# The last eight experts on three accumulators, and the closing sum in eight pieces

### What is the reference?

```python
x = x + _L0_attn_ref(_layernorm(x), ...)
x = x + _L0_xattn_ref(_layernorm(x), ctx_1024, ctx_1024, ...)
x = x + _L0_ffn_ref(_layernorm(x), ...)

# in _L0_ffn_ref: T = 4096 tokens, TOPK = 8, NUM_EXPERTS = 64, CAPACITY = 160
buf = jnp.zeros((NUM_EXPERTS, CAPACITY, H), x.dtype).at[se, rank].set(x[st], mode='drop')
h = jnp.einsum('ech,efh->ecf', buf, expert_w1)
x1, x2 = jnp.split(h, 2, axis=-1)
out = jnp.einsum('ecf,ehf->ech', x1 * jax.nn.silu(x2), expert_w2)
y = out[se, jnp.clip(rank, 0, CAPACITY - 1)]
y = jnp.where(valid[:, None], y * sw[:, None].astype(y.dtype), 0.0)
combined = jnp.zeros((T, H), x.dtype).at[st].add(y)
return (shared_out + combined).reshape(B, S, H)
```

### Which lines change?

The last two quads, 14 and 15, use accumulators 0, 1, 2, 0 and 1, 2, 0, 1 for their experts. So accumulator 3 is complete behind quad 13 and is loaded alone while work goes on; 0, 1 and 2 are loaded behind the last add. The waits of the adds in both quads follow the new owners: in quad 14 the add of chunk 3 waits for chunks 0 and 1 of its own quad; in quad 15 the add of chunk 3 does so, and that of chunk 2 waits for chunks 3 and 4 of quad 14. All pieces are half as wide (512 columns, 256 KB), eight for each accumulator, and VectorE makes three adds for each piece, in the order of the pieces.

```diff
--- before.py
+++ after.py
@@ -56,14 +56,14 @@
 QUADS, CHUNKS, ACCS = EXPERTS // 4, 5, 4
 WRING, QRING, YRING = 6, 2, 3
 SECOND = TOKENS + SPARE
-PART = 8 * DIM
+PART, PARTS = 4 * DIM, 8
 
 
 C_ID, C_MASK, C_TRI, C_BASE = 0, P, 2 * P, 3 * P
 C_COS = C_BASE + EXPERTS
 C_SIN = C_COS + 2 * SEQ
 C_OFF = C_SIN + 2 * SEQ
-C_OWN = C_OFF + 2 * CHUNKS
+C_OWN = C_OFF + 3 * CHUNKS
 C_END = C_OWN + CHUNKS * 4
 
 
@@ -83,7 +83,8 @@
     c[:, C_BASE:C_BASE + EXPERTS] = np.arange(EXPERTS) * CAP + 1
     owner = (np.arange(CHUNKS)[None] * P + np.arange(P)[:, None]) // CAP
     c[:, C_OFF:C_OFF + CHUNKS] = owner * SECOND
-    c[:, C_OFF + CHUNKS:C_OWN] = owner % 2 * SECOND
+    for n, accs in enumerate(((0, 1, 2, 0), (1, 2, 0, 1))):
+        c[:, C_OFF + (n + 1) * CHUNKS:C_OFF + (n + 2) * CHUNKS] = np.take(accs, owner) * SECOND
     c[:, C_OWN:C_END] = (owner[:, :, None] == np.arange(4)).reshape(P, CHUNKS * 4)
     return c
 
@@ -235,7 +236,7 @@
 
         EWT = sb("EWT", [P, WRING, EW])
         er = sb("er", [P, QRING, CHUNKS, ROW])
-        offs = sb("offs", [P, 2, CHUNKS], I32)
+        offs = sb("offs", [P, 3, CHUNKS], I32)
         tok4 = sb("tok4", [P, YRING, CHUNKS], I32)
         own4 = sb("own4", [P, CHUNKS, 4])
         gate4 = sb("gate4", [P, YRING, CHUNKS])
@@ -247,12 +248,12 @@
 
         KTf = KT[:, :, :].rearrange("p a b -> p (a b)")
         Vf = V[:, :, :, :].rearrange("p a b c -> p (a b c)")
-        parts = [[(x3T, n) for n in range(4)], [(pe2f, 0), (pe2f, 1), (pe2f, 2), (pTf, 0)],
-                 [(pTf, 1), (pTf, 2), (KTf, 0), (KTf, 1)], [(KTf, 2), (Vf, 0), (Vf, 1), (Vf, 2)]]
+        places = [(x3T, 8), (pe2f, 6), (pTf, 6), (KTf, 6), (Vf, 6)]
+        parts = [(home, n) for home, count in places for n in range(count)]
 
         def part(acc, j):
 
-            home, n = parts[acc][j]
+            home, n = parts[PARTS * acc + j]
             return home[:, n * PART:(n + 1) * PART]
 
         ps = es.enter_context(nc.psum_tensor("ps", [P, 8, BANK], F32))
@@ -357,8 +358,8 @@
         e_add = [sem(f"e_add{c}") for c in range(CHUNKS)]
         e_own = sem("e_own")
         s_off = sem("s_off")
-        f_early = [sem(f"f_early{j}") for j in range(4)]
-        f_late = [sem(f"f_late{j}") for j in range(4)]
+        f_early = [sem(f"f_early{j}") for j in range(PARTS)]
+        f_late = [sem(f"f_late{j}") for j in range(PARTS)]
         f_pair = sem("f_pair")
         f_sum = sem("f_sum")
         f_out = sem("f_out")
@@ -468,21 +469,20 @@
 
             for p in range(2):
                 sp.wait_ge(d_st[p], 16 * (TOKENS // BANK // 2))
-            for c in (2, 3, 4):
-                sp.wait_ge(e_add[c], 16 * (QUADS - 1))
-            for j in range(4):
-                load_part(2, j, f_early)
+            for c in (3, 4):
+                sp.wait_ge(e_add[c], 16 * (QUADS - 2))
+            for j in range(PARTS):
                 load_part(3, j, f_early)
             for c in range(CHUNKS):
                 sp.wait_ge(e_add[c], 16 * QUADS)
-            for j in range(4):
-                load_part(0, j, f_late)
-                load_part(1, j, f_late)
+            for j in range(PARTS):
+                for acc in range(3):
+                    load_part(acc, j, f_late)
             final = out[0:TOKENS, :].rearrange("(p r) c -> p (r c)", p=P)
-            for j in range(4):
+            for j in range(PARTS):
                 sp.wait_ge(f_sum, j + 1)
                 sp.dma_start(final[:, j * PART:(j + 1) * PART], part(0, j)).then_inc(f_out, 16)
-            sp.wait_ge(f_out, 64)
+            sp.wait_ge(f_out, 16 * PARTS)
 
 
         @block.gpsimd
@@ -563,18 +563,25 @@
             pool.wait_ge(s_acc, 16)
             for p in range(2):
                 pool.wait_ge(d_st[p], 16 * (TOKENS // BANK // 2))
-            for q in range(QUADS - 1):
+            for q in range(QUADS - 2):
                 add(q, 0, (0, q), (1, q))
                 add(q, 1, (2, q))
                 add(q, 2, (3, q))
                 add(q, 3, (4, q))
                 add(q, 4)
 
-            q = QUADS - 1
+            q = QUADS - 2
             add(q, 0, (0, q), (1, q))
             add(q, 1, (2, q))
-            add(q, 2, (0, q + 1), (1, q + 1))
-            add(q, 3, (2, q + 1))
+            add(q, 2, (3, q))
+            add(q, 3, (0, q + 1), (1, q + 1))
+            add(q, 4)
+
+            q = QUADS - 1
+            add(q, 0, (1, q), (2, q))
+            add(q, 1, (2, q), (3, q))
+            add(q, 2, (3, q), (4, q))
+            add(q, 3, (0, q + 1), (1, q + 1))
             add(q, 4)
 
 
@@ -1335,19 +1342,17 @@
                     for c in range(CHUNKS):
                         wait(dve, e_add[c], 16 * (q - YRING + 1))
                     dve.tensor_tensor(tok4[:, q % YRING, :], rows_q[:, :, ROW - 1].bitcast(I32),
-                                      offs[:, int(q == QUADS - 1), :], ALU.add)
+                                      offs[:, max(0, q - QUADS + 3), :], ALU.add)
                     dve.wait_ge(e_own, q + 1)
                     dve.tensor_reduce(gate4[:, q % YRING, :], own4[:, :, :], AX.X, ALU.add).then_inc(e_row, 1)
 
 
-            for j in range(4):
-                dve.wait_ge(f_early[j], 32)
+            for j in range(PARTS):
+                dve.wait_ge(f_late[j], 48)
+                dve.tensor_tensor(part(0, j), part(0, j), part(1, j), ALU.add).then_inc(f_pair, 1)
+                dve.wait_ge(f_early[j], 16)
                 dve.tensor_tensor(part(2, j), part(2, j), part(3, j), ALU.add).then_inc(f_pair, 1)
-            dve.wait_ge(f_pair, 4)
-            for j in range(4):
-                dve.wait_ge(f_late[j], 32)
-                dve.tensor_tensor(part(0, j), part(0, j), part(1, j), ALU.add).then_inc(f_pair, 1)
-                dve.wait_ge(f_pair, 5 + j)
+                dve.wait_ge(f_pair, 2 * j + 2)
                 dve.tensor_tensor(part(0, j), part(0, j), part(2, j), ALU.add).then_inc(f_sum, 1)
```

### What did one profiled run look like?

How to read it: one execution, slowest core, us unless ns; L and a number is a source line. 1 busy time by engine, 2 the same in 40 slices (tenths; PEclk the granted TensorE clock), 3 DMA queues, 4 the chain that set the end, 5 groups by cost and what they waited for, 6 DMA issues and landing times.

```text
span 645.0 us, 12003 instructions
## 1 busy us (share of the span) xinstructions
PE 568.4 (88%) x3796; PEld 481.5 (75%) x3796; DVE 402.1 (62%) x1721; ACT 301.3 (47%) x810; POOL 408.3 (63%) x392
## 2 busy tenths in 40 slices
PE   4997999999997868999999799999999999999500
PEld 3885777888786755788887466679999999999400
DVE  3896788888987896688878643334444444444326
ACT  2654566666564543666665422224444444444100
POOL 3762047777777777757777777715667677677430
PEclk9999999999998997999999999999999999999855
DMA  8998246666555910333343001139999999999659
GB/s 255 310 217 162 76 131 194 192 188 185 152 161 181 318 45 7 106 107 115 114 159 141 1 18 34 33 111 261 285 299 282 299 295 297 282 308 246 156 160 370
DMA packets 97013, 116.99 MB, mean 181 GB/s; under 512 B 13905, under 2 KB 81810, under 8 KB 96952
## 3 DMA queue, kind: packets, MB, share of 16 engines
q1 hardware_dynamic: 73144, 102.97, 51.4%
q0 software_dynamic: 23808, 13.26, 12.2%
HBM read 84.24 MB, written 49.26 MB: 207 GB/s over the span
## 4 chain that ended last, share of the span: by engine, by line
PE 64%; POOL 11%; DVE 8%; issue 6%; DMA 5%; ACT 3%; SPq 1%; POOLq 0%; DVEq 0%
PE ps L809 16%; PE ps L678 12%; PE ps L704 12%; POOL slots L543 10%; PE ps L819 8%; PE ps L698 6%; DMA out<-yr,tok 2%; PE ps L602 2%; DMA pT<-out 1%; PE ps L799 1%; PE ps L827 1%; DVE rsn L1010 1%; PE ps L628 1%; ACT xn L884 1%; DMA bo_all<-bo 1%
## 5 line engine op out<-in xcount | busy, mean ns | idle before, releaser
L543 POOL DMA_INDIRECT slots<-rows,idx x256 | 250.8, 980 | 103.4 <-issue 76.5
L557 POOL DMA_INDIRECT out<-yr,tok x80 | 124.9, 1561 | 77.5 <-issue 33.5
L809 PE MATMUL ps<-xeT,EWT 128*128 128x160 f32 x768 | 115.0, 299 | 0.4 <-ACT xeT L968 0.4
L809 PEld LDWEIGHTS ps<-xeT,EWT 128*128 128x128 f32 x768 | 106.3, 190 | 0.6 <-ACT xeT L968 0.6
L678 PE MATMUL ps<-KT,q2T 128*128 128x512 f32 (+1 forms) x256 | 103.9, 530 | 0.1
L704 PE MATMUL ps<-V,pT 128*128 128x128 f32 (+1 forms) x832 | 98.2, 275 | 0.0
L704 PEld LDWEIGHTS ps<-V,pT 128*128 128x128 f32 (+1 forms) x832 | 95.4, 192 | 0.0
L1316 DVE TENSOR_TENSOR g<-sil,ps 128x480 f32<-128x480 f32 x64 | 41.9, 655 | 77.5 <-PE ps L809 60.3
L929 ACT ACTIVATE pT<-ps 128x512 f32<-128x512 f32 (+1 forms) x128 | 59.0, 515 | 25.2 <-PE ps L698 23.7
L678 PEld LDWEIGHTS ps<-KT,q2T 128*128 128x128 f32 x256 | 44.6, 194 | 32.7 <-issue 32.7
L947 ACT ACTIVATE pe<-ps,nmx 128x1024 f32<-128x1024 f32 x64 | 59.1, 928 | 15.5 <-DVE nmx L1234 15.2
(11 more groups left out here) (156 smaller groups left out, 908.6 us busy)
## 6 DMA issues: line engine op xcount, KB each, us to landing
EWT<-ew SPq DMA_DIRECT2D x64, 576.0 KB, 5.4
KT<-ctxT SPq DMA_DIRECT2D x16, 800.5 KB
V<-ctxN SPq DMA_DIRECT2D x16, 768.0 KB
slots<-blank SPq DMA_DIRECT2D x2, 3860.0 KB, 33.2
er<-slots SPq DMA_DIRECT2D x16, 482.5 KB, 6.0
out<-zero SPq DMA_DIRECT2D x1, 6464.0 KB, 27.4
slots<-rows,idx POOLq DMA_INDIRECT x256, 2.1
out<-pe SPq DMA_DIRECT2D x8, 256.0 KB, 2.3
```

The source lines that it names most:

```text
L543: pool.indirect_dma_start(slots, bass.IndirectOffsetOnAxis(ap=idx[:, r, k:k + 1], axis=0), rows[:, r, :], None, bounds_check=last_slot, oo ...
L557: pool.indirect_dma_start(out, bass.IndirectOffsetOnAxis(ap=tok4[:, q % YRING, c:c + 1], axis=0), yr[:, q % YRING, c, :], None, bounds_che ...
L809: last = mm(ps[:, bank + p, j * CAP:(j + 1) * CAP], EWT[:, e % WRING, f0 + j * P:f0 + (j + 1) * P], xeT[:, (e // 4) % 2, at:at + CAP], sta ...
```

### What were the times without the change?

| what | value |
|---|---|
| median of 3 runs (lowest to highest) | 647.78 us (647.0 to 648.62) |
| profiled execution, its own time | 646.85 us |
| its span | 645.0 us |
| granted TensorE clock, mean | 0.961 |
| busy PE, DVE, ACT, POOL | 88%, 62%, 47%, 63% |
| chain that ended last, by engine | PE 64%, POOL 11%, DVE 8%, issue 6%, DMA 5%, ACT 3% |
| adds, `out<-yr,tok` (L557) | 80, mean 1561 ns of GpSimd each |

### What happened to the run time?

About level: a run takes 0.45% less time than it did.

The changed kernel took 644.91 us (median of 8 runs, 642.5 to 646.35) against 647.65 us; the ratio is 0.9955, 95% interval 0.9941 to 0.9969, so it is faster by 0.45%, 2.7 us. A later repeat, again beside the kernel before, gave 0.9950 (0.9929 to 0.9970).

A forecast was written before the change was run, and what follows sets the result against it. Bound by the last quad's scatter-adds waiting for one another, then the closing sum's transfers, not arithmetic: 9.5 us gained less 4.8 us lost gives 4.7 us gained, so 643.1 us, between 640.0 and 648.0 us.

The forecast's parts named there:

- The last quad's adds: 9.5 us gained: Quad 15's scatter-adds: fewer early-load bytes shorten their waits, so the last landing comes at 616.5 us instead of 626.0.
- The early load holds up the fourth add of quad 14 by 2 us: Quad 14: its fourth add waits for chunk 1 beside the early loads and may start 2 us later.
- The rival: Early loads hold up quad 14's chunk 1 for 9.5 us, later adds move 3 us; sum 3 us slower; about 649 us.
- The further 2.1 MB cost 5.2 us, and 2 KB rows another 1 us: Closing sum: reads 6.3 MB instead of 4.2, 5.2 us more at 406 GB/s; 2 KB row pieces may add 1 us.
- VectorE just keeps up: Closing sum: VectorE's three half-size adds, about 1.9 us a piece, just keep up with the transfers.
- Smaller pieces save 1.4 us at the end: Behind the last landing: two adds and a store took 5.5 us; smaller pieces save about 1.4 us.

### Why was the prediction right in direction, with a gain too large by 1.9 us?

The forecast was 643.1 us, 4.7 us under the median of 647.78 us; measured were 644.91 us, 2.7 us (2.74) under the 647.65 us beside it. The direction held, and the range of 640.0 to 648.0 us held the time. **The main cause of the measured gain:** the last quad's adds no longer wait 8.73 and 2.92 us for landings, because the early loads are nearly through when they start: in the 5 us window in which most of these adds run (610 to 615 us) the DMA engines moved 32 GB/s, where they moved 380 GB/s before and the add that the others waited for was still on its way. The last add landed and the late loads began 9.6 and 10.4 us behind the start of VectorE's last scaling in two profiles of the changed kernel, and 20.1 and 18.6 us behind it in two of the kernel before. **The main cause of its being so small:** two thirds of those 9.3 us are given back in the closing sum, the stretch from the first late load to the end, which went from 18.9 and 19.3 us to 25.3 and 25.6 us because a third accumulator has to be read when nothing else is left to do.

Step by step:

- *The last quad's adds: 9.5 us gained.* This held, 9.3 us in the means of two profiles each. The reason given was that with two accumulators read early and two experts to each of the last, one add took 9.53 us to land beside 4.2 MB of loads and the next two waited in a row. In the changed kernel's first profile the waits are 1.74, 1.07 and 0.75 us, and the last add lands in 3.31 us. The Trainium skill, in "DMA: Bandwidth & Descriptors", section "Issuing engines are not separate DMA queues", says that DMAs of all issuers run on the same 16 engines and interleave; the traces agree, with an add at 6.92 us beside the early loads of the new kernel and 3.28 us without. The slow landings seem to be nearly all of it. An estimate from the traces: had the adds of the kernel before landed in 3.3 us each, with their waits for one another as they were, the third would have started at 608.4 us instead of 615.38, and the last would have landed at about 617 us instead of 626.0, so 11 us behind the last scaling. No run separated the new owners from the earlier and smaller early load.
- *The early load holds up the fourth add of quad 14 by 2 us.* The place was only partly right. In the first of the changed kernel's two profiles that add waited 1.74 us for a landing, which moved it by 0.3 us against the last scaling; the longer holdup is of the first add of quad 15, which waits for the third of quad 14 and started 1.1 to 1.9 us later against the last scaling than before (603.25 against 606.0 us before, 606.52 against 608.2 and 604.84 against 605.7 us after). POOL worked that off, so the last landing came when it was forecast. The rival, a full 9.5 us wait of the fourth add that moves all later ones, did not happen: the second add of quad 14, for which it waits, was issued 1.1 and 1.7 us before the early loads began and landed in 4.9 and 3.3 us. The slow landing came to the third add, with 7.0 and 7.8 us, and there was time for most of it before the first add of quad 15.
- *The further 2.1 MB cost 5.2 us, and 2 KB rows another 1 us.* The sum of 6.2 us came out, 6.3 us were lost, but how it divides is not shown. With the large pieces of before, so with rows of 4 KB, the third accumulator already brought the closing sum to 25.2 us, 5.9 and 6.3 us more than before. With small pieces on either side it cost 4.9 and 5.1 us (20.45 us with the old accumulators, 25.3 and 25.6 us with the new). That VectorE just keeps up, as was forecast, the experiments bear out: with a third of VectorE's adds left out the kernel was no faster than with all (0.9956 of the time before, against 0.9955 and 0.9950), with a third of the late loads left out it was (0.9921), and with both left out 0.9865.
- *Smaller pieces save 1.4 us at the end.* **This is the step that failed.** The kernel before had two adds and a store behind the last load's landing, 5.5 us, and the forecast made that 4.1 us. In the changed kernel it took 5.4 and 5.5 us from the first add of the last piece to the end. A small piece has three adds, 2.0 us, where the two large ones took 2.5 us; and a store of half the size ended 3.4 and 3.5 us behind the last add (4.0 us with small pieces on the old accumulators), where one of full size took 3.1 us. From its issue the last half-size store landed in 2.9 and 3.0 us (3.5 us on the old accumulators), a last one of full size in 2.6 us in three profiles; why half the bytes take no less isn't shown. Against large pieces with three accumulators, whose end took 6.7 us, 1.2 to 1.4 us are saved there, but the closing sum took 25.2 us with them and the kernel was as fast (0.9962 against 0.9955): the small ones lose it at the start, with 324 against 401 GB/s in the same 5 us window. With only the small pieces, on the old accumulators, the kernel took 1.0018 of the time before (1.0002 to 1.0033) and its closing sum 20.45 us instead of 18.9 and 19.3.

Put together: 5.2 and 1.0 us without the saving of 1.4 us are 6.2 us, and 6.3 us were lost. That missing 1.4 us is most of the 1.9 us by which the forecast gain was too large. Told by the runs that change one thing at a time it divides otherwise: with large pieces the third accumulator cost about 6 us where 5.2 were forecast, and the small pieces on top of it cost 0.1 to 0.4 us where they were to save 0.4 (1.4 less the 1.0 for their rows). In both orders the small pieces gave nothing back. The rest is within what an execution varies: the experts started between 437.1 and 439.7 us in profiles of kernels that are the same up to there.

What is not settled: why transfers with small pieces start slower. Each has as many rows with half the bytes; the issue of one took 0.43 us in either size, and neither was varied by itself. Nor was the kernel before run with its early loads at another time or left out, so the share of the slow landings in its waits stays an estimate.

### What carries over to other kernels?

Work that is moved out of a chain of dependent DMAs has to be priced together with what it puts behind the last result: here 9.3 us less waiting cost 6.3 us more reading, at a point where no other work is left to hide the transfers. An engine that stands back to back on the chain of waits isn't for that reason the only limit; where a second resource is full in the same windows, take a part of each away, one at a time and then both. A finer pipeline is judged by the whole stage and not by its last piece: here the last piece got shorter than a large one with three adds, and the start got slower by as much.

### What did the runs show of the hardware that was not expected?

- In the closing sums one core's loads from and stores to device memory ran at 388 to 405 GB/s with rows of 2 KB and at 384 to 411 GB/s with rows of 4 KB once they were under way (5 us windows with a DMA share of 1.01 and more); the start was slower with 2 KB (264 against 392 and 383 GB/s in the second four us).
- A scatter-add of 128 rows of 512 bytes landed in 3.2 to 3.4 us in the changed kernel's last quad, behind the early loads. The slowest beside 2.1 MB of loads took 7.0 to 7.8 us in six profiles, the slowest beside 4.2 MB 9.5, 7.8 and 7.0 us in three others; that more bytes make it slower isn't shown. Such an add should not be what others wait for while bulk loads are queued.
- Leaving out a third accumulator's load alone gave back 3 us and leaving out a third of VectorE's adds alone 0, but both together 5 us: loads and adds were limits of nearly the same length, which no single experiment would have shown.
